# Spectral filter on one core: row-group float32 products in place of split bfloat16 products, with fewer energy and peak steps

## The chip, the cores and the metric

The kernel runs on one core of one Trainium2 chip. The metric is the device time of one execution in microseconds, the median of the runs shown. Engines are named as the profile names them: PE (TensorE; PEld is its loading of stationary operands), DVE (VectorE), ACT (ScalarE), POOL (GpSimd), SP (SyncE, which issues all transfers here).

## What is computed

Input `x` is (16, 256, 128, 128) in float32. For each of 16 batches, 256 channels are projected to 16 modes, each mode is transformed by a 2-D FFT, a gain map is derived from the angular distribution of the magnitudes, the spectrum is multiplied by it, transformed back, expanded to 256 channels and added to `x`.

```python
x_proj = jnp.einsum('mc,bchw->bmhw', w_in, x)
fs = jnp.fft.fftshift(jnp.fft.fft2(x_proj, norm='ortho'), axes=(-2, -1))
mag_avg = jnp.abs(fs).mean(axis=1)
energy = segment_sum(mag_avg * high_mask, bin_idx, 180)      # by angle
es = 0.25 * left + 0.5 * energy + 0.25 * right
is_peak = (es > es.mean()) & (es > roll(es, 1)) & (es > roll(es, -1))
topv, topi = jax.lax.top_k(where(is_peak, es, -inf), 2)
...
gain = 1.2 near a peak's angle (15 degrees), 0.8 elsewhere above the radius, 1 below it
x_enh = jnp.fft.ifft2(jnp.fft.ifftshift(fs * gain, ...)).real
return x + jnp.einsum('cm,bmhw->bchw', w_out, x_enh)
```

## The kernel before, in words

All work is written out by hand, engine by engine, with semaphores between engines; no scheduler changes the order. A batch is 16 tiles of 8 image rows (`TILES`, `ROWS`), each 1 MB in and 1 MB out. A tile lies in one of 22 slots in SBUF (`SLOTS`), in which the result is added in place and from which it is stored; so 6 tiles of the next batch can be loaded (`SPARE`) while a whole batch waits.

**SP** (`load`, L331; `store`, L336) issues, for batch b, the loads of tiles 0 to 5, then alternates: the store of the old batch's tile t-5, the load of tile t, to tile 15, and then the old batch's last six stores. It works in order: a load waits until the store that frees its slot has landed, a store until its tile has been added, and what is queued behind waits too.

**A batch goes through these stages.** `stream(old, new)` does two things side by side: it expands and adds the old batch's tiles, and projects the new batch's. `project` (L381) is 8 products of 32 stationary columns, four column groups of the array at a time; ACT copies (L561), `turn_tile` transposes (L392), ACT writes (L571), DVE folds rows for the second half of the tiles (L729, L730). Then `transform`: L483 and L492 on PE, squares and square roots on ACT (L614, L621), sums of squares and copies of the spectrum on DVE (L768, L774). `sum_modes` (L503) adds 16 modes with an identity as the stationary operand. `sum_bins` (L517) sums magnitudes by angle, and L525 adds the four bands and spreads the energies over all partitions. `direct` on DVE (L801 to L868) splits the magnitudes into bfloat16 parts, later smooths, finds two peaks and makes and applies the gain. PE meanwhile projects the next batch's tiles 0 and 1 (`AHEAD`) if they have landed, and goes on to `back` (L532), whose results ACT and DVE copy (L642, L873).

**The expansion before.** PE makes two tiles' filtered rows in PSUM (`filter_rows`, L415). ACT, DVE and POOL split them into three bfloat16 parts (L578, L742, L744, L666). For each half tile (a unit, 32 in a batch) `pick_terms` (L427) gathers 8 terms of parts with 12 products by 0/1 matrices, ACT copies them as bfloat16 (L585), and `expand` (L441) makes 256 channels with two products of 512 columns. DVE adds (L735). So float32 accuracy is kept with bfloat16 products. There are two PSUM buffers for the result.

`keep_warm` (L398) issues products whose results nobody reads, at points where PE would otherwise be idle.

## Time and profile before

| | |
|---|---|
| median of 3 runs | 1620.03 us (1618.14 to 1623.46) |
| the profiled execution | 1633.37 us |
| its span, first to last instruction | 1631.6 us |
| mean granted PE clock | 0.983 of 2.4 GHz |
| PE busy, share of the span | 90% |
| DVE, ACT, POOL busy | 65%, 40%, 5% |
| DMA of tiles, share of 16 engines' span | 85.9% |
| HBM read and written | 269.5 MB and 268.4 MB |

The times in the rows further down are microseconds from the start of the span, unless marked ns. A busy share is an average over stages with different limits, and matmuls are pipelined, so a busy PE is not PE at its peak. Some rows of matmuls can be missing from a trace.

### The profile page before, as it was taken

The page shows a single profiled execution, that of the slowest core. Times are in us where ns is not written, and L with a number is a line of the kernel's source. Part 1 is how long each engine was busy: PE and PEld are TensorE (multiplying, and loading weights), DVE is VectorE, ACT ScalarE, POOL GpSimd, SP SyncE. Part 2 cuts the span into 40 slices and gives each one's busy share as a digit, 9 for nine tenths or more (in the row PEclk, how much of TensorE's full clock was granted, in tenths as well). Part 3 has the DMA queues.
Part 4 walks back from the last instruction along what each step waited for, and adds up shares of the span by engine and source line. Part 5 has one row for each costly group of instructions (what it writes and reads, how often), then busy time and mean ns, then how long its engine had stood idle before and what let it go on. Part 6 is the DMA issues. An engine that isn't in the chain of part 4 may idle for free.

```text
span 1631.6 us, 40162 instructions
## 1 busy us (share of the span) xinstructions
PE 1466.3 (90%) x17172; PEld 1086.3 (67%) x17360; DVE 1058.1 (65%) x1890; ACT 660.5 (40%) x1473; POOL 75.3 (5%) x116
## 2 busy tenths in 40 slices
PE   5799897999989999898999989899899998989977
PEld 1476775767767666676767767676676766767665
DVE  7377574766756666575765766567576675757667
ACT  1334343443534434343443534344244343534433
POOL 0000000000000000000000000000000000000000
PEclk9999999999999999999999999999999999999999
DMA  9649799697997979899697997969979797997938
GB/s 343 250 152 385 310 366 358 256 394 304 382 384 290 396 263 385 333 352 396 252 381 283 390 392 269 389 261 410 356 288 393 285 378 314 378 383 260 397 138 353
DMA packets 140832, 540.52 MB, mean 331 GB/s; under 512 B 8944, under 2 KB 9456, under 8 KB 140656
## 3 DMA queue, kind: packets, MB, share of 16 engines
q1 hardware_dynamic: 140656, 537.95, 85.9%
q8 instruction: 138, 2.26, 0.5%
q14 instruction: 38, 0.31, 0.0%
HBM read 269.48 MB, written 268.44 MB: 330 GB/s over the span
## 4 chain that ended last, share of the span: by engine, by line
PE 53%; DMA 30%; DVE 10%; ACT 3%; issue 2%; SPq 1%; DVEq 0%
DMA out<-x_slots 18%; PE ps L427 14%; DMA x_slots<-in_x 12%; PE ps L381 10%; PE ps L441 9%; PE ps L415 6%; PE ps L532 4%; PE ps L398 3%; PE ps L483 3%; PE ps L392 2%; DVE x_slots L735 2%; DVE spectrum L873 1%; PE ps L492 1%; ACT room L614 1%; DVE spectrum L774 1%
## 5 line engine op out<-in xcount | busy, mean ns | idle before, releaser
L735 DVE TENSOR_TENSOR x_slots<-ps,x_slots 128x1024 f32<-128x1024 f32 x512 | 617.9, 1220 | 165.1 <-PE ps L441 155.8
L427 PEld LDWEIGHTS ps<-room,pick 128*128 128x128 fp8e4 x6144 | 384.2, 98 | 114.2
L427 PE MATMUL ps<-room,pick 128*128 128x128 bf16 x6144 | 423.8, 219 | 0.0
L585 ACT CAST room<-ps 128x512 bf16<-128x512 f32 x512 | 299.6, 585 | 306.5 <-PE ps L427 305.2
L381 PE MATMUL ps<-x_slots,w_in_sb 128*32 128x256 f32 x4096 | 289.6, 402 | 68.7 <-DMA x_slots<-in_x 50.2
L441 PE MATMUL ps<-room,w_terms 128*128 128x512 bf16 x836 | 264.9, 380 | 21.2 <-issue 10.4
L561 ACT COPY projected<-ps 128x256 f32<-128x256 f32 x256 | 95.3, 372 | 303.4 <-PE ps L381 303.4
L381 PEld LDWEIGHTS ps<-x_slots,w_in_sb 128*32 128x32 f32 x4096 | 111.1, 112 | 159.5 <-DMA x_slots<-in_x 65.3
L398 PE MATMUL ps<-w_terms 128*128 128x256 bf16 x1440 | 193.9, 275 | 0.0
L398 PEld LDWEIGHTS ps<-w_terms 128*128 128x128 bf16 x1440 | 137.0, 99 | 31.9 <-issue 12.8
L415 PE MATMUL ps<-mats_sb,spectrum 128*128 128x128 f32 x1024 | 143.5, 282 | 14.1 <-DVE spectrum L873 10.6
L666 POOL TENSOR_TENSOR room<-room 128x256 bf16<-128x256 f32 x112 | 75.0, 670 | 1541.1 <-DVE room L744 1541.1
L441 PEld LDWEIGHTS ps<-room,w_terms 128*128 128x128 bf16 x1024 | 78.4, 97 | 89.9 <-issue 46.7
L415 PEld LDWEIGHTS ps<-mats_sb,spectrum 128*128 128x128 f32 x1024 | 124.3, 191 | 20.3 <-DVE spectrum L873 13.9
L392 PE MATMUL ps<-mats_sb,projected 128*128 128x128 f32 x512 | 107.9, 294 | 15.1 <-ACT projected L561 15.1
L742 DVE TENSOR_TENSOR room<-ps,room 128x256 f32<-128x256 f32 x128 | 54.3, 424 | 94.3 <-ACT room L578 90.2
L729 DVE TENSOR_TENSOR image<-image,late_rows 128x128 f32<-128x128 f32 x128 | 37.2, 291 | 98.8 <-ACT late_rows L571 98.8
L768 DVE TENSOR_TENSOR room<-room 128x260 f32<-128x260 f32 x64 | 27.1, 423 | 102.7 <-ACT room L614 102.7
L392 PEld LDWEIGHTS ps<-mats_sb,projected 128*128 128x128 f32 x512 | 53.6, 146 | 50.4 <-ACT projected L561 50.3
L578 ACT CAST room<-ps 128x256 bf16<-128x256 f32 x128 | 47.6, 372 | 82.0 <-PE ps L415 82.0
L532 PE MATMUL ps<-mats_sb,spectrum 128*128 128x128 f32 x512 | 63.0, 282 | 16.5 <-DVE spectrum L868 16.5
L483 PE MATMUL ps<-mats_sb,image 128*64 128x130 f32 x1024 | 69.3, 300 | 9.0 <-DVE image L730 9.0
(77 smaller groups left out, 973.3 us busy)
## 6 DMA issues: line engine op xcount, KB each, us to landing
x_slots<-in_x SPq DMA_DIRECT2D x256, 1024.0 KB, 8.7
out<-x_slots SPq DMA_DIRECT2D x256, 1024.0 KB, 10.0
mats_sb<-in_mats SPq DMA_DIRECT2D x1, 609.5 KB, 4.3
x_slots<-in_w_out_t SPq DMA_DIRECT2D x8, 16.0 KB, 5.5
x_slots<-in_bin_numbers SPq DMA_DIRECT2D x1, 90.0 KB, 3.3
theta_sb<-in_theta SPq DMA_DIRECT2D x1, 65.0 KB, 3.9
x_slots<-in_bins SPq DMA_DIRECT2D x1, 65.0 KB, 3.6
swing_sb<-in_swing SPq DMA_DIRECT2D x1, 32.5 KB, 3.2
```

Of the source, the lines that this page charges most:

```text
L381: mm = nc.tensor.matmul(pj[BAND * j:BAND * j + BAND, :], w_in_sb[:, k, :], xs[:, b.slot(t), k, 2 * W * rows:2 * W * rows + 2 * W], start=( ...
L392: mm = nc.tensor.transpose(tr[:, to, :], pc[:, W * r:W * r + W], matrix["ident"])
L398: nc.tensor.matmul(ps[:, bank, 0:C], w_terms[:, 0:P], w_terms[:], start=True, stop=True, skip_group_check=True)
L415: mm = nc.tensor.matmul(yp[:, W * i:W * i + W], turned[:, at:at + P], table, start=(sine == 0), stop=(sine == 1), skip_group_check=True)
L427: mm = nc.tensor.matmul(terms[u % 2][:, W * r:W * r + W], pick[:, part, stands, :], y_parts[pair % 2][:, part, W * i:W * i + W], start=(pa ...
L441: mm = nc.tensor.matmul(expanded[u % 2][:, k, :], w_terms[:, P * k:P * k + P], stack[u % 2], start=True, stop=True, skip_group_check=True)
L483: mm = nc.tensor.matmul(half[g][64 * d:64 * d + 64, m // 2, place], xt[:, MG * g + m, 64 * d:64 * d + 64], table, start=True, stop=True, t ...
L532: mm = nc.tensor.matmul(back_h[g][:, m, :], spectrum[:, MG * g + m, 1:1 + P], matrix["back_h"], start=True, stop=True, skip_group_check=True)
L561: nc.scalar.copy(pc[:], pj).then_inc(pc_copied, 1)
L585: nc.scalar.copy(stack[u % 2], terms[u % 2]).then_inc(stacked, 1)
L666: nc.gpsimd.tensor_tensor(part[:, 2, :], y_rest, part[:, 1, :], ALU.subtract).then_inc(y_split, 1)
L735: nc.vector.tensor_tensor(rows, expanded[u % 2], rows, ALU.add).then_inc(added, 1)
```

## The change

It does five things.

- **Expansion.** The filtered rows stay float32. `filter_rows` makes a block of 32 image rows at once (4 blocks, 8 products each) into one PSUM bank, so that the rows' 16 modes lie on 32-partition groups; ACT copies a block to SBUF (`copy_rows`). A pair (tile, half of the channels) is two float32 products of 512 columns with 32 active rows each, at two row groups of the array (`tile_position=(BAND * g, 0)`), straight from the weights in float32. 32 pairs in a batch, in the order `ORDER`, three PSUM buffers. The splits on ACT, DVE and POOL, `pick_terms` and the bfloat16 terms are gone.
- **Sum of the modes.** 16 products of 65 columns onto one sum in place of 8 of 130 onto two, which DVE added.
- **Smoothing.** Four products with shifted operands add up the smoothed energies in PSUM, in place of one product and two DVE steps.
- **Spectrum copies** of groups 2 and 3 on DVE come behind the magnitude parts.
- **Peaks and gain.** Fewer DVE steps: the radius mask becomes a per-point threshold, and the constant factor of the gain moves into the back-transform tables.

`keep_warm` counts change too: 12 to 2 ahead of `back`, 8 to 6 ahead of the bins, 4 ahead of each of the first six pairs.

```diff
+WARM_PAIRS = 6
-UNITS = 2 * TILES
-UROWS = ROWS // 2
-PAIRS = TILES // 2
-PAIR_AT = {2 * pair - 2: pair for pair in range(2, PAIRS)}
+PAIRS = 2 * TILES
+BLOCKS = 4
+BLOCK_AT = {2: 1, 6: 2, 10: 3}
+ORDER = [(0, 0), (0, 1), (1, 0), (1, 1)] + [
+    (t + i, k) for t in range(2, TILES, 2) for k in range(NK) for i in range(2)]
+DONE = [max(n for n, (tile, _) in enumerate(ORDER) if tile == t) + 1 for t in range(TILES)]
...
             def store(b, t):
-                sp.wait_ge(added, b.at(UNITS, 2 * t + 2))
+                sp.wait_ge(added, b.at(PAIRS, DONE[t]))
...
+            def expand(b, n):
+
+                t, k = ORDER[n]
+                block = t // BLOCK_TILES
+                pe.wait_ge(y_copied, b.at(BLOCKS, block + 1))
+                if n >= 3:
+                    pe.wait_ge(added, b.at(PAIRS, n - 2))
+                if n < WARM_PAIRS:
+                    keep_warm(4, 2 * (n % 3))
+                for i in range(2):
+                    chunk = 2 * (t % BLOCK_TILES) + i
+                    stands = 2 * BANDS - 1 - chunk if block >= BLOCKS // 2 else chunk
+                    g, e = stands % BANDS, stands // BANDS
+                    rows = slice(BAND * g, BAND * g + BAND)
+                    mm = nc.tensor.matmul(expanded[n % 3][:, i, :], w_out_sb[rows, e, P * k:P * k + P],
+                                          y_sb[block % 2][rows, :], start=True, stop=True,
+                                          tile_position=(BAND * g, 0), skip_group_check=True)
                 mm.then_inc(ex_ready, 1)
...
                 if old:
-                    keep_warm(10, 7)
+                    keep_warm(10, 5)
                     filter_rows(old, 0)
-                    keep_warm(10, 7)
-                    filter_rows(old, 1)
-
-                    pe.wait_ge(y_split, old.at(PAIRS, 1))
-                    keep_warm(1, 7)
-                    pick_terms(old, 0)
+                    keep_warm(4, 5)
...
+                for s in range(TILES + lead + 1 if new else TILES):
+                    if new and ahead <= s - lead - 1 < TILES:
+                        turn_tile(new, s - lead - 1)
+                    if old and s < TILES:
+                        expand(old, 2 * s)
+                        expand(old, 2 * s + 1)
+                        if s in BLOCK_AT:
+                            filter_rows(old, BLOCK_AT[s])
+                    if new and ahead <= s - lead < TILES:
+                        if s - lead in WARM_BEFORE:
+                            keep_warm(WARM_BEFORE[s - lead])
+                        project(new, s - lead)
...
                     pe.wait_ge(rooted, b.at(GROUPS, g + 1))
-                    for m in range(0, MG, 2):
-                        mm = nc.tensor.matmul(mag_sums, matrix["ident"], roots[g % 2][:, HW_ * m:HW_ * m + 2 * HW_],
-                                              start=(g == 0 and m == 0), stop=(g == GROUPS - 1 and m == MG - 2),
+                    for m in range(MG):
+                        mm = nc.tensor.matmul(mag_sums, matrix["ident"], roots[g % 2][:, HW_ * m:HW_ * m + HW_],
+                                              start=(g == 0 and m == 0), stop=(g == GROUPS - 1 and m == MG - 1),
...
-                keep_warm(4, 1)
+                keep_warm(3, 3)
                 pe.wait_ge(energy_copied, b.at(2, 2))
-                nc.tensor.matmul(e_bcast, matrix["gather"], energy[:], start=True, stop=True).then_inc(bcast_ready, 1)
+                for n, shift in enumerate((0, 1, 1, 2)):
+                    mm = nc.tensor.matmul(es_ps, matrix["gather"], energy[:, shift:shift + NBINS],
+                                          start=(n == 0), stop=(n == 3))
+                mm.then_inc(bcast_ready, 1)
+                pe.wait_ge(z_copied, b.at(2 * GROUPS, 2 * GROUPS))
...
-                    keep_warm(12)
+                    keep_warm(2)
                     back(b.before())
...
-                keep_warm(8, 1)
+                keep_warm(6, 1)
                 sum_bins(b)
...
+            def copy_rows(b, block):
+                act.wait_ge(y_ready, b.at(BLOCKS, block + 1))
...
+                nc.scalar.copy(y_sb[block % 2].rearrange("p (i n) -> p i n", i=CHUNK), yp).then_inc(y_copied, 1)
...
-                for g in range(GROUPS - 2, GROUPS):
-                    copy_spectrum(g)
...
-                link(nc.vector.tensor_reduce(mag, mag_sums.rearrange("p (i k) -> p k i", i=2), AX_X, ALU.add))
...
                 nc.vector.tensor_tensor(part[:, 2], rest, part[:, 1], ALU.subtract).then_inc(parts_ready, 1)
+                for g in range(GROUPS - 2, GROUPS):
+                    copy_spectrum(g)
...
-                link(nc.vector.tensor_copy(e_all, e_bcast))
-
-                link(nc.vector.scalar_tensor_tensor(out=smooth_a, in0=e_all[:, 1:181], scalar=2.0,
-                                                    in1=e_all[:, 0:180], op0=ALU.mult, op1=ALU.add))
...
-                link(nc.vector.tensor_scalar(inside, near[:, 1], -NEAR2 * FAR2, None, ALU.is_ge))
-                link(nc.vector.scalar_tensor_tensor(out=both, in0=near[:, 0], scalar=-NEAR2 * FAR2, in1=inside,
-                                                    op0=ALU.is_ge, op1=ALU.add))
-
-                link(nc.vector.scalar_tensor_tensor(out=scaled, in0=both, scalar=1.0, in1=swing_sb[:],
-                                                    op0=ALU.subtract, op1=ALU.mult))
-                link(nc.vector.tensor_scalar(gain[:], scaled, 1.0, None, ALU.add))
+                link(nc.vector.tensor_tensor(inside, near, reach_sb[:], ALU.is_ge))
+                link(nc.vector.scalar_tensor_tensor(out=gain[:], in0=inside[:, 0], scalar=GAIN_BASE, in1=inside[:, 1],
+                                                    op0=ALU.add, op1=ALU.add))
```

The line numbers of the changed kernel differ: projection L365, transposes L376, warm-up L382, filter L397, pairs L415, transform L453 and L462, modes L473, bins L487, energies L496, back transform L506.

**PE, from the back transform to the first products of the expansion, before** (L532 back transform, L398 warm-up, L415 filter, L427 picking, L441 expansion):

```order
L532 MATMUL ps<-mats_sb,spectrum 128x128 x16
L398 MATMUL ps<-w_terms 128x256 x10
L415 MATMUL ps<-mats_sb,spectrum 128x128 x4
L398 MATMUL ps<-w_terms 128x256 x10
L415 MATMUL ps<-mats_sb,spectrum 128x128 x4
L398 MATMUL ps<-w_terms 128x256
L427 MATMUL ps<-room,pick 128x128 x24
L441 MATMUL ps<-room,w_terms 128x512 x2
L427 MATMUL ps<-room,pick 128x128 x12
```

and now:

```order
L506 MATMUL ps<-mats_sb,spectrum 128x128 x16
L382 MATMUL ps<-mats_sb 128x256 x10
L397 MATMUL ps<-mats_sb,spectrum 128x128 x8
L382 MATMUL ps<-mats_sb 128x256 x8
L415 MATMUL ps<-room,w_out_sb 128x512 x2
L382 MATMUL ps<-mats_sb 128x256 x4
L415 MATMUL ps<-room,w_out_sb 128x512 x2
L382 MATMUL ps<-mats_sb 128x256 x4
L415 MATMUL ps<-room,w_out_sb 128x512 x2
```

The second pair of tiles' filter products and the picking products no longer stand ahead of the first expansion products; warm-up products stand ahead of each of them. A row of the changed kernel's L415 is one pair.

**PE, the last three projections' surroundings in a stream, before** (L381 is the projection, of tile 14 and, last, of tile 15; L392 the transposes):

```order
L427 MATMUL ps<-room,pick 128x128 x12
L398 MATMUL ps<-w_terms 128x256 x12
L381 MATMUL ps<-x_slots,w_in_sb 32x256 x8
L441 MATMUL ps<-room,w_terms 128x512 x2
L392 MATMUL ps<-mats_sb,projected 128x128 x2
L441 MATMUL ps<-room,w_terms 128x512 x2
L398 MATMUL ps<-w_terms 128x256 x4
L381 MATMUL ps<-x_slots,w_in_sb 32x256 x8
```

and now (L365 is the projection, L376 the transposes):

```order
L376 MATMUL ps<-mats_sb,projected 128x128 x2
L415 MATMUL ps<-room,w_out_sb 128x512 x4
L382 MATMUL ps<-mats_sb 128x256 x12
L365 MATMUL ps<-x_slots,w_in_sb 32x256 x8
L376 MATMUL ps<-mats_sb,projected 128x128 x2
L382 MATMUL ps<-mats_sb 128x256 x4
L365 MATMUL ps<-x_slots,w_in_sb 32x256 x8
```

Behind the projection of tile 14 stood four products of 512 columns ahead of the warm-up and tile 15; now only the transposes and the warm-up stand there.

**DVE, from the last spectrum copies to the smoothing, before** (L774 the copies, L801 the reduction, L804 to L807 the magnitude parts, L810 the energies' copy):

```order
L774 COPY spectrum<-ps 128x4x65 x2
L768 TENSOR_TENSOR room<-room 128x260 x2
L774 COPY spectrum<-ps 128x4x65 x4
L801 TENSOR_REDUCE room<-ps 128x65
L804 CAST magnitude_parts<-room 128x65
L805 TENSOR_TENSOR room<-room,magnitude_parts 128x65
L806 CAST magnitude_parts<-room 128x65
L807 TENSOR_TENSOR magnitude_parts<-room,magnitude_parts 128x65
L810 COPY room<-ps 128x182
```

and now (L679 the copies, L711 to L714 the parts, L719 and L720 the first steps behind the energies):

```order
L679 COPY spectrum<-ps 128x4x65 x2
L685 TENSOR_TENSOR room<-room 128x260 x2
L711 CAST magnitude_parts<-ps 128x65
L712 TENSOR_TENSOR room<-ps,magnitude_parts 128x65
L713 CAST magnitude_parts<-room 128x65
L714 TENSOR_TENSOR magnitude_parts<-room,magnitude_parts 128x65
L679 COPY spectrum<-ps 128x4x65 x4
L719 COPY room<-ps 128x1
L720 COPY room<-ps 128x1
```

The last four copies stand behind the parts, and the reduction is gone.

## Rows read from the trace of the kernel before

**Rows 1.** Stage table of one batch: stretch, its length, busy time by engine, PEclk, DMA share, GB/s

```profile
657.50:686.60 29.10, 25.36 (x303) 20.14 (x304) 15.15 (x53) 9.32 (x25) 0.00 (x0) 1.00 1.02 412
686.60:695.80 9.20, 8.09 (x93) 6.89 (x92) 5.67 (x10) 4.50 (x8) 0.67 (x1) 1.00 0.06 22
695.80:706.00 10.20, 10.09 (x127) 7.60 (x127) 8.20 (x10) 4.91 (x10) 0.67 (x1) 1.00 0.89 263
706.00:747.00 41.00, 40.25 (x506) 28.75 (x515) 29.98 (x40) 20.18 (x45) 3.35 (x5) 1.00 1.02 416
...
751.00:754.80 3.80, 1.68 (x13) 0.80 (x15) 2.76 (x4) 0.67 (x2) 0.00 (x0) 1.00 1.02 405
```

**Rows 2.** Timeline of SP's queue, 690 to 760: start, length, line, transfer, count

```profile
695.79 2.65 SPq L336 DMA_DIRECT2D out<-x_slots  x2
700.70 0.38 SPq L331 DMA_DIRECT2D x_slots<-in_x  x1
701.78 0.37 SPq L336 DMA_DIRECT2D out<-x_slots  x1
```

**Rows 3.** The chain that ended last, in order of time: start, length, what

```profile
680.56 1.97 PE ps L398 x18
...
713.00 1.00 PE ps L381 x16
...
721.01 1.00 PE ps L381 x16
722.01 0.54 PE ps L441 x2
...
726.98 0.43 PE ps L441 x2
...
754.76 1.11 PE ps L381 x16
...
758.01 6.09 PE ps L483 x64
...
1546.20 3.77 PE ps L483 x64
```

**Rows 4.** Timeline, sum of the modes to gain: start, length, engine, line, operation

```profile
1458.66 1.05 PE L503 MATMUL ps<-room,mats_sb 128*128 128x130 f32 x8
...
1459.90 1.43 DVE L774 COPY spectrum<-ps 128x260 f32<-128x260 f32 x4
...
1461.25 0.29 DVE L801 TENSOR_REDUCE room<-ps 128x65 f32<-128x130 f32 x1
...
1464.97 0.35 DVE L810 COPY room<-ps 128x182 f32<-128x182 f32 x1 [2.35 <-PE ps L525]
...
1467.64 0.34 DVE L830 MAX8 top<-room 128x8 f32<-128x180 f32 x1
...
1470.43 0.20 DVE L843 TENSOR_SCALAR room<-room 128x65 f32<-128x65 f32 x1
...
1471.41 0.23 DVE L853 TENSOR_TENSOR spectrum<-spectrum,gain 128x64 f32<-128x64 f32 x1
```

**Rows 5.** Loads of stationary float32 columns by line: ns min/median/max, first and last start

```profile
L381 PEld LDWEIGHTS ps<-x_slots,w_in_sb x4096: 106/110/178, 11.7 to 1543.7; 128*32 128x32 f32 x196
...
L483 PEld LDWEIGHTS ps<-mats_sb,image x1024: 132/137/232, 69.0 to 1549.6; 128*64 128x64 f32 x171
...
L532 PEld LDWEIGHTS ps<-mats_sb,spectrum x512: 186/192/333, 90.4 to 1573.0; 128*128 128x128 f32 x171
```

**Rows 6.** Timeline, first filter products, first adds, and one projection of a tile

```profile
688.07 1.16 PE L415 MATMUL ps<-mats_sb,spectrum 128*128 128x128 f32 x8 [0.88 <-DVE spectrum L873]
...
693.41 4.62 DVE L735 TENSOR_TENSOR x_slots<-ps,x_slots 128x1024 f32<-128x1024 f32 x4 [0.91 <-PE ps L441]
...
1467.45 1.07 PE L381 MATMUL ps<-x_slots,w_in_sb 128*32 128x256 f32 x16
```

**Rows 7.** Page, costliest groups: busy us, mean ns of one, idle before

```profile
L585 ACT CAST room<-ps 128x512 bf16<-128x512 f32 x512 | 299.6, 585 | 306.5 <-PE ps L427 305.2
```

**Rows 8.** Timeline of SP's queue, last batch, 1578 to 1632

```profile
1583.07 42.20 SPq L336 DMA_DIRECT2D out<-x_slots  x16
```

More of the change, by code:

```diff
@@ L203, in spectral_filter @@
         room = sb("room", [P, 7 * GW])
[L204 to L207 removed]
+        y_sb = [room[:, 512 * s:512 * s + 512] for s in range(2)]
         parts = sb("magnitude_parts", [P, PARTS * HW_ + BAND - PARTS], BF16)
@@ L404, in filter_rows @@
                     pe.wait_ge(v_copied, b.at(GROUPS, GROUPS))
                 else:
-                    pe.wait_ge(y_rested, b.at(PAIRS, pair))
-                for i in range(2):
-                    t = 2 * pair + i
-                    above = min(t, TILES - 1 - t)
+                    pe.wait_ge(y_copied, b.at(BLOCKS, block))
+                late = block >= BLOCKS // 2
+                half_block = BLOCKS - 1 - block if late else block
+                for i in range(CHUNK):
+                    rows = CHUNK - 1 - i if late else i
@@ L412, in filter_rows @@
                     for sine in range(2):
-                        table = matrix["back_w" if not sine else "sine_back_w" if t < TILES // 2 else "late_sine_back_w"]
-                        at = P * (TILES // 2 * sine + above)
-                        mm = nc.tensor.matmul(yp[:, W * i:W * i + W], turned[:, at:at + P], table,
+                        table = matrix["back_w" if not sine else "late_sine_back_w" if late else "sine_back_w"]
+                        mm = nc.tensor.matmul(yp[:, i, :], turned_rows[:, sine, half_block, rows, :], table,
@@ L658, in _ @@
             stream(Batch(B - 1), None)
-        @block.gpsimd
-        def _(pool):
-            def split(b, pair):
-                pool.wait_ge(y_middle, b.at(PAIRS, pair + 1))
-                part = y_parts[pair % 2]
-                nc.gpsimd.tensor_tensor(part[:, 2, :], y_rest, part[:, 1, :], ALU.subtract).then_inc(y_split, 1)
-            def step(b):
-                for pair in range(1, PAIRS):
-                    split(b.before(), pair)
-            for number in range(1, B):
-                step(Batch(number))
-            for pair in range(1, PAIRS):
-                split(Batch(B - 1), pair)
         @block.vector
@@ L751, in stream, with add @@
-                if old:
-                    take_high(0)
-                    take_high(1)
-                lead, ahead = (LEAD, AHEAD) if old else (0, 0)
-                for s in range(max(TILES + lead, TILES + 1) if new else TILES + 1):
-                    if old and 1 <= s <= TILES:
-                        add(2 * s - 1)
-                    if old and s in PAIR_AT:
-                        take_high(PAIR_AT[s])
+                def add(n):
+                    dve.wait_ge(ex_ready, old.at(PAIRS, n + 1))
+                    t, k = ORDER[n]
+                    rows = xs[:, old.slot(t), k, :].rearrange("p (i n) -> p i n", i=2)
+                    nc.vector.tensor_tensor(rows, expanded[n % 3], rows, ALU.add).then_inc(added, 1)
@@ L760, in stream, with copy_spectrum @@
+                lead, ahead = (LEAD, AHEAD) if old else (0, 0)
+                for s in range(TILES + lead + 1 if new else TILES):
                     if old and s < TILES:
                         add(2 * s)
-                    if new and TILES // 2 <= s - lead < TILES:
-                        fold(s - lead)
+                        add(2 * s + 1)
+                    if new and TILES // 2 <= s - lead - 1 < TILES:
+                        fold(s - lead - 1)
+            def copy_spectrum(g):
+                for c in range(2):
+                    nc.vector.tensor_copy(spectrum[:, MG * g:MG * g + MG, HW_ * c:HW_ * c + HW_],
+                                          spec[g][:, c]).then_inc(z_copied, 1)
@@ L769, in add_squares @@
                                             ALU.add).then_inc(squares_added, 1)
-                def copy_spectrum(g):
-                    for c in range(2):
-                        nc.vector.tensor_copy(spectrum[:, MG * g:MG * g + MG, HW_ * c:HW_ * c + HW_],
-                                              spec[g][:, c]).then_inc(z_copied, 1)
                 for g in range(GROUPS):
```

230 lines of the change are left out of this document (69 added, 161 removed).

## The prediction

> **What bounds the kernel now.** I read the stage table of one batch first, then SP's queue, then the chain, and last the stretches in which the change works. The stage table [rows 1] shows the DMA rings full (1.02 busy, 412 and 416 GB/s) for 29.1 and 41 us of a batch and empty (0.06) for 9.2 us, from 686.6 to 695.8. So the time is a loop of two parts. Part B is transfer: from the first store of the old batch (695.79 [rows 2]) to the landing of the new batch's tile 15 (its projection starts at 754.76 [rows 3]), 59 us. A load and a store of 1.05 MB each take 5.0 us at 416 GB/s; TensorE needs 4.0 a tile (713.00 to 721.01 is two tiles), works ahead until it has caught up, and then waits. Part A is computation: from there through transform, energies, peaks, gains, back transform and first rows to the first add and the first store. The rings have 12 transfers to do under it and run dry before it ends. **A microsecond less in A is a microsecond less per batch; work taken off TensorE in B is worth nothing.** The 90% busy of TensorE misleads: most of the 6144 row-picking products that go were in B.
>
> **The profiled execution** took 1633.4 us, with a span of 1631.6; the median of the runs is 1620.0. I sum differences on the profiled one and take them off the median.
>
> **The change, part by part** (per batch, on A).
>
> *Sum of the modes.* Before, 16 records of 130 columns, 0.111 us apart (8 took 1.05, of which 0.27 is the tail) [rows 4]; now 32 of 65 columns. Streaming 65 columns would take half, 0.056. But each record first loads 128 stationary columns, and float32 loads last 110, 137 and 192 ns for 32, 64 and 128 columns [rows 5]: 0.85 ns a column, about 0.11 us of pure loading for 128. Bounds: 0.056 apart if loads don't limit, 0.111 if they do. I take 0.11, since no row shows a float32 load of 128 columns come sooner after another. Then the last of 32 starts at 1458.66 + 31 x 0.11 = 1462.07 and ends 0.22 later, and the cast of L804 starts at 1462.3 in place of 1461.58 (1461.25, 0.29 and the hand-over): **+0.7**. At the other bound the square root of the last group sets it and the cast starts near 1461.15: -0.4.
>
> *Spectra copied later, reduction gone.* The four copies (1459.90, 1.43 us) and the reduction [rows 4] were the last wait ahead of the cast. They leave, but the products above are late in their place: no further gain. The copies now run where VectorE idles 2.35 ahead of L810 [rows 4], hidden; without that cover they would cost 1.4.
>
> *Smoothing and peaks.* TensorE does four products of 180 columns for one of 182: six records more, 0.15 each by their columns, +0.9. VectorE: from the first step behind them to the MAX it took 2.67 (1464.97 to 1467.64) [rows 4]. Now two one-element copies (0.2), the sum with its accumulator (0.4) and three steps of 0.36 to 0.44 by the steps that were there: 1.8, so -0.85. Together **+0.1**. Behind the peaks one wide step stands for two narrow ones and one of two last steps goes too: 1470.43 to 1471.41 was 0.98 [rows 4], now 0.31 + 0.26: **-0.4**. This stretch of A: +0.4.
>
> *Warm-up products ahead of the back transform*, 18 to 8. They cost only where the load of the next batch's tile 1 came late and VectorE was ready first: six pieces of the chain like 680.56 [rows 3]. The ten that go are 1.1 us, and VectorE's +0.4 is hidden there too; I put 0.5 a piece. Stretch in all: 16 x 0.4 - 3 = **+3.4 us**. Bounds: -18 (loads don't limit) and +7.
>
> *First rows to first store.* Before, 5.34 from the filter (688.07) to the first add (693.41), and adds 1.16 apart [rows 6]. Now: 16 filter records 0.111 apart with their tail, 2.05; ScalarE's 512 columns, 0.59 [rows 7]; four warm-up products, 0.11 each by 680.56, with their start 0.65; the first pair; 0.1 of handing over. A pair is four records of 512 columns in two row groups. Four column groups did run side by side: 16 records of 256 columns in 1.07 [rows 6], so 0.2 a set of four. I take two row groups as side by side too, since that row is the nearest: 2 x 0.43 + 0.17 of tail. First add 4.4 after the filter starts, 0.9 sooner. The second pair comes 1.45 later (0.86, warm-up 0.44, changes of tiling 0.15), where adds were 1.16 apart; the store needs two adds: 0.25 lost. **-0.65 x 16 = -10.4 us.** Bounds: -0.9 a batch if the second pair overlaps more, +1.1 to +1.7 if the two groups run one after the other.
>
> A change of tiling costs 0.11 by the trace: behind the projection two products of L441 take 0.54 in the chain, elsewhere 0.43 [rows 3]. The Trainium skill (TensorEngine Tiling (Array Packing), Key Properties) says that a change of tiling mode drains TensorE. By that rule each change would cost a record's whole tail, 0.17 to 0.27; with four of them ahead of the first store that is some 0.3 a batch, and the forecast would be 1619. I keep the measured 0.11.
>
> *In the stream* VectorE drops its splits, POOL all it had, ScalarE 32 casts, TensorE about 1 us a tile: nothing, DMA needs 5.0. But the third store comes later behind the first, 8.7 us, where it was 6.0 (695.79, 701.78) [rows 2]: pairs 4 and 5 wait on warm-up, and eight filter products stand ahead of pair 6. Until then the rings moved 263 GB/s, not 415 [rows 1], with six transfers issued; I cost it at nothing, bounds 0 and +2.6 a batch.
>
> *Last batch.* Its 16 stores were issued over 42.2 us [rows 8], paced by adds. Now VectorE's adds need 2.4 a tile and the ring 2.6 (1.05 MB at some 400 GB/s): **-2.5 us**, bounds 0 and -5.
>
> *Clock.* In six of 15 batches the transform was long, as 6.09 at 758.01 against 3.77 [rows 3]: the granted clock was 1.2 GHz there and 2.4 GHz in the others. Ahead of it TensorE had awaited tile 15, busy 1.68 of 3.8 us [rows 1]. The change takes four 512-column products (0.54 + 0.43, about 0.9 us) out of exactly that wait and puts nothing there. I take 1.5 such batches more, at 2.3 us each (6.09 less 3.77): **+3.5 us**. Bounds: none more, or all 15, nine more.
>
> Sum: 3.4 - 10.4 - 2.5 + 3.5 = -6.0 us: **1614 us**.
>
> **Rivals.**
> - *Column loads don't bind* (faster). The sum of modes then gains 0.4 where I charge 0.7: 16 x -1.15 = -18, **1596**. For: no row has a float32 record of under 128 columns with a full load. Against: the slope of the three loads.
> - *The clock falls in every batch* (slower). Place: the wait for tile 15; price 2.3 a batch. Without its clock term the forecast is at -9.5, so four batches more cancel the change and from seven on it is slower. With nine: -9.5 + 20.7, **1631**. For: 0.9 us less work in a wait that already cost the clock six times. Against: nine batches held with little more work.
> - *The third store is late and the ring starves* (slower): half of the 2.6 in 15 batches, +20: **1634**. Against: the ring was slow there with six transfers issued.
> - *The row groups don't run side by side* (slower). A pair is 1.71; the first store comes 1.7 later than forecast, 27 us; the last stream takes 16 x (3.4 + 0.5) = 62 for 42.2, +22: **1663**. Against: column groups do overlap.
> - *B gives back what A gains*, as transfers started earlier meet the same slow stretch: **1620**.
>
> The Trainium skill (TensorE: Matmul & The Clock Gate, Measured speedup vs the span model) has four row tiles of 512 columns at 3.07 times one; by it two pairs take an estimated 1.11 us, which lies between my figure for overlapping neighbours and for one pair after the other. No run here shows it.
>
> **How the numbers follow.** This kernel can be told from no change at about 0.3%, 4.9 us. Forecast 0.40 (its own spread of some 8 us puts 0.24 faster, 0.14 within, 0.02 slower); loads don't bind 0.18; clock 0.16; third store 0.10; no overlap 0.06; given back 0.10. Faster 0.24 + 0.18 = 0.42, same 0.14 + 0.10 = 0.24, slower 0.34. The range runs from the first rival with the better end of the last batch, 1592, to the slower rivals and 6 us of their spread, 1640; the missing overlap and the tails of the others, under 0.2, are outside.
>
> **What the profile of the changed kernel would show.** Mode products 0.11 apart and the cast 3.6 after the first of them; spectrum copies done before the smoothing; first add 4.4 after the filter starts; pairs 1.45 apart for six pairs; third store 8.7 behind the first and part B still near 59; seven or eight long transforms. I am wrong if a pair's four records take 1.7 us, if mode products stand 0.06 apart, if B moves by over 1 us, or if over ten transforms are long.

## The result and the profile after

The changed kernel takes 1692.1 us (median of 4 runs, 1678.45 to 1699.11) where the kernel before took 1621.74 beside it: a ratio of 1.042, 95% interval 1.034 to 1.051. The forecast was 1614 us with a range up to 1640. It was wrong, in sign and in size.

The profiled execution has a span of 1697.3 us, 65.7 more than before. Cut at the first store and at tile 15's projection, as in the prediction:

| per profiled execution | before | after | difference |
|---|---|---|---|
| part A, tile 15's projection to first store, mean of 16 | 39.07 us | 39.73 us | +0.66 x 16 = +10.6 |
| part B, first store to tile 15's projection, mean of 15 | 59.47 us | 63.01 us | +3.54 x 15 = +53.1 |
| ahead of the first cycle, and behind the last first store | 66.0, 48.5 us | 66.8, 49.7 us | +2.0 |
| transforms at 1.2 GHz | 6 of 15 | 11 of 15 | |

So the time went into part B, which the prediction had counted at nothing. The stage table of one batch, columns as in [rows 1] (after the length: busy us and count of PE, PEld, DVE, ACT and POOL, then PEclk, DMA share, GB/s):

```profile
681.50:712.90 31.40, 28.98 (x310) 23.30 (x311) 13.58 (x45) 9.24 (x25) 0.00 (x0) 0.89 1.00 387
712.90:721.80 8.90, 7.79 (x52) 4.42 (x49) 4.02 (x4) 2.18 (x3) 0.00 (x0) 1.00 0.02 8
721.80:733.00 11.20, 10.71 (x80) 4.99 (x82) 7.27 (x7) 1.34 (x3) 0.00 (x0) 1.00 0.85 312
733.00:737.60 4.60, 3.61 (x44) 1.38 (x44) 3.92 (x4) 1.13 (x3) 0.00 (x0) 1.00 0.91 227
737.60:780.00 42.40, 34.08 (x284) 14.58 (x284) 23.98 (x29) 8.38 (x21) 0.00 (x0) 0.84 0.99 367
780.00:784.40 4.40, 3.60 (x38) 2.05 (x35) 3.04 (x6) 0.76 (x2) 0.00 (x0) 1.00 0.92 290
```

Read the last two columns. The longest stretch has the engines of the DMA rings 0.99 busy, yet 367 GB/s where before had 416 at 1.02 [rows 1]: the rings are not idle, their packets take longer. TensorE has less to do (34.08 of 42.4), and its granted clock is 0.84 of 2.4 GHz in this stretch. SP's queue in the same batch:

```profile
721.85 3.59 SPq L319 DMA_DIRECT2D out<-x_slots  x2
725.86 1.76 SPq L314 DMA_DIRECT2D x_slots<-in_x  x1
731.29 0.37 SPq L319 DMA_DIRECT2D out<-x_slots  x1
731.71 0.47 SPq L314 DMA_DIRECT2D x_slots<-in_x  x1
732.42 0.80 SPq L319 DMA_DIRECT2D out<-x_slots  x1
736.58 0.38 SPq L314 DMA_DIRECT2D x_slots<-in_x  x1
```

The third store goes at 731.29, 9.44 us behind the first (before: 5.99 [rows 2]). The next load stands behind it on SP, though its slot is free. What makes it late is in the chain of the same batch:

```profile
714.55 2.06 PE ps L397 x16
716.63 0.59 ACT room L552
717.28 0.61 PE ps L382 x4
717.89 1.06 PE ps L415 x4
718.94 0.54 PE ps L382 x4
719.49 1.06 PE ps L415 x4
...
725.35 0.55 PE ps L382 x4
725.89 1.06 PE ps L415 x4
726.95 1.98 PE ps L397 x16
728.93 1.07 PE ps L415 x8
730.00 1.04 PE ps L365 x16
```

Six pairs of 1.06 us, each with 0.54 of warm-ups ahead of it: 1.60 apart. Then 1.98 us of the second block's filter, and only behind it the pair that the third store needs. The row with x8 is two pairs, in four row groups, in the 1.07 us that one pair takes.

The steps of part A, from the timeline (start, length, engine, line, operation):

```profile
694.30 3.68 PE L473 MATMUL ps<-room,mats_sb 128*128 128x65 f32 x32
698.01 0.27 DVE L711 CAST magnitude_parts<-ps 128x65 bf16<-128x65 f32 x1 [2.39 <-PE ps L473]
698.99 1.42 DVE L679 COPY spectrum<-ps 128x260 f32<-128x260 f32 x4
702.38 0.16 DVE L719 COPY room<-ps 128x1 f32<-128x1 f32 x1 [1.96 <-PE ps L496]
...
704.16 0.35 DVE L730 MAX8 top<-room 128x8 f32<-128x180 f32 x1
718.99 1.23 DVE L666 TENSOR_TENSOR x_slots<-ps,x_slots 128x1024 f32<-128x1024 f32 x1 [4.50 <-PE ps L415]
720.59 1.22 DVE L666 TENSOR_TENSOR x_slots<-ps,x_slots 128x1024 f32<-128x1024 f32 x1 [0.38 <-PE ps L415]
```

**What is inside part B.** A packet of 4 KB takes 0.159 us in the undisturbed stretches of every trace here. I worked out from the packet records how much longer than 0.160 us the packets took, summed and divided by the 16 engines ("stretched"), and how long the engines had nothing ("empty"), in us per batch:

| kernel | part B | empty | stretched | 0-11 us behind the first store | 11-20 | 20-50 | 50 to end |
|---|---|---|---|---|---|---|---|
| before | 59.47 | 1.09 | 5.45 | 2.43 | 0.22 | 1.02 | 1.77 |
| changed | 63.01 | 2.34 | 7.46 | 1.10 | 2.09 | 2.27 | 2.00 |

Of the 3.54 us, 1.25 is empty ring and 2.01 is stretched packets; the rest I can't assign.

### The profile page after: what moved, and what is told of

It is laid out like the page before. It is cut to its first block, busy times and chain, and to the rows that moved or that the text cites. A ratio compares the mean times of both kernels' runs of the same rounds, so it can differ in the third digit from the quotient of the medians.

```text
span 1697.3 us, 29218 instructions
## 1 busy us (share of the span) xinstructions
PE 1404.8 (83%) x12666; PEld 803.5 (47%) x12666; DVE 927.0 (55%) x1493; ACT 369.7 (22%) x897; POOL 0.2 (0%) x4
## 4 chain that ended last, share of the span: by engine, by line
PE 46%; DMA 38%; DVE 9%; ACT 5%; issue 1%; SPq 1%; DVEq 0%
DMA out<-x_slots 29%; PE ps L415 11%; DMA x_slots<-in_x 9%; PE ps L365 6%; PE ps L397 5%; PE ps L453 4%; PE ps L382 4%; PE ps L506 4%; PE ps L462 3%; PE ps L473 3%; PE ps L376 3%; DVE x_slots L666 2%; ACT projected L535 2%; ACT spectrum L606 2%; PE ps L496 1%
## 5 line engine op out<-in xcount | busy, mean ns | idle before, releaser
L365 PE MATMUL ps<-x_slots,w_in_sb 128*32 128x256 f32 x4096 | 310.2, 425 | 113.8 <-DMA x_slots<-in_x 95.3
L415 PE MATMUL ps<-room,w_out_sb 32*128 32x512 f32 x2048 | 377.6, 684 | 1.7 <-DVE x_slots L666 1.7
L365 PEld LDWEIGHTS ps<-x_slots,w_in_sb 128*32 128x32 f32 x4096 | 115.5, 117 | 308.5 <-DMA x_slots<-in_x 142.2
L382 PE MATMUL ps<-mats_sb 128*128 128x256 bf16 x1514 | 226.8, 285 | 3.8 <-ACT room L552 3.8
L376 PE MATMUL ps<-mats_sb,projected 128*128 128x128 f32 x512 | 123.8, 327 | 111.1 <-ACT projected L535 111.1
L382 PEld LDWEIGHTS ps<-mats_sb 128*128 128x128 bf16 x1514 | 138.8, 101 | 133.4 <-issue 105.5
L376 PEld LDWEIGHTS ps<-mats_sb,projected 128*128 128x128 f32 x512 | 55.5, 152 | 243.8 <-ACT projected L535 243.8
L397 PEld LDWEIGHTS ps<-mats_sb,spectrum 128*128 128x128 f32 x1024 | 119.1, 191 | 54.9 <-issue 36.4
L397 PE MATMUL ps<-mats_sb,spectrum 128*128 128x128 f32 x1024 | 131.3, 281 | 14.0 <-ACT spectrum L606 13.1
L415 PEld LDWEIGHTS ps<-room,w_out_sb 32*128 32x128 f32 x2048 | 102.0, 194 | 73.1 <-issue 69.5
L552 ACT COPY room<-ps 128x512 f32<-128x512 f32 x64 | 37.5, 585 | 321.3 <-PE ps L397 321.3
L453 PE MATMUL ps<-mats_sb,image 128*64 128x130 f32 x1024 | 78.9, 327 | 7.4 <-DVE image L660 7.4
L453 PEld LDWEIGHTS ps<-mats_sb,image 128*64 128x64 f32 x1024 | 75.0, 170 | 14.1 <-DVE image L660 14.1
L506 PE MATMUL ps<-mats_sb,spectrum 128*128 128x128 f32 x512 | 64.1, 285 | 19.6 <-DVE spectrum L762 19.6
L506 PEld LDWEIGHTS ps<-mats_sb,spectrum 128*128 128x128 f32 x512 | 61.3, 199 | 23.5 <-DVE spectrum L762 16.8
L545 ACT COPY late_rows<-ps 128x128 f32<-128x128 f32 x128 | 49.7, 388 | 87.5 <-PE ps L376 68.4
L545 ACT COPY image<-ps 128x128 f32<-128x128 f32 x128 | 48.9, 382 | 69.7 <-PE ps L376 69.7
L462 PE MATMUL ps<-image,mats_sb 128*128 128x260 f32 x256 | 61.1, 389 | 0.0
```

Source lines behind the costliest of these rows:

```text
L365: mm = nc.tensor.matmul(pj[BAND * j:BAND * j + BAND, :], w_in_sb[:, k, :], xs[:, b.slot(t), k, 2 * W * rows:2 * W * rows + 2 * W], start=( ...
L376: mm = nc.tensor.transpose(tr[:, to, :], pc[:, W * r:W * r + W], matrix["ident"])
L382: nc.tensor.matmul(ps[:, bank, 0:C], idle[:, 0:P], idle, start=True, stop=True, skip_group_check=True)
L397: mm = nc.tensor.matmul(yp[:, i, :], turned_rows[:, sine, half_block, rows, :], table, start=(sine == 0), stop=(sine == 1), skip_group_che ...
L415: mm = nc.tensor.matmul(expanded[n % 3][:, i, :], w_out_sb[rows, e, P * k:P * k + P], y_sb[block % 2][rows, :], start=True, stop=True, til ...
L453: mm = nc.tensor.matmul(half[g][64 * d:64 * d + 64, m // 2, place], xt[:, MG * g + m, 64 * d:64 * d + 64], table, start=True, stop=True, t ...
```

## Experiments

Times of the kernel before beside each call were 1616.4 to 1622.6 us; ratios are against it. "Third store at" is the mean distance from the first store in the profiled execution.

**e1, filter of block 1 moved.**

```diff
-BLOCK_AT = {2: 1, 6: 2, 10: 3}
+BLOCK_AT = {3: 1, 6: 2, 10: 3}
```

> The second block's filter moves from ahead of the seventh pair to behind the eighth. The third store should fall from 9.4 us behind the first to about 7.3. Theory 1 (the ring runs dry because the third store is late, and that is the 3.6 us a batch between the first store and tile 15's projection): 2.05 us x 15 less, about 30 us, so near 1662 us. Rival (the stretch is longer for another reason: the memory's slow stretch, or TensorE's own pace in the stream): under 8 us less.

1670.6 us (ratio 1.035, 1.027 to 1.042), 21 less than the changed kernel. Third store at 7.5, part B 61.05: 1.96 less for 1.9 us of earlier store. The fall that theory 1 expects is there, a little short in the medians.

**e2, and the pairs in plain order of tiles.**

```diff
-ORDER = [(0, 0), (0, 1), (1, 0), (1, 1)] + [
-    (t + i, k) for t in range(2, TILES, 2) for k in range(NK) for i in range(2)]
+ORDER = [(t, k) for t in range(TILES) for k in range(NK)]
```

> As the run before, and the pairs in plain order of tiles, so that the third store needs six pairs and not seven. The third store at about 6.4 us behind the first. Theory 1: 3 us x 15 less than the changed kernel, about 45 us, so near 1647 us, and if neighbouring pairs of one tile run at the same row groups' pace nothing is lost. Rival: under 8 us less, or more time since pairs follow one another in another order of row groups.

1674.5 us (1.035, 1.028 to 1.041). A miss: the third store is at 6.4, but part B is back at 63.3, and the fifth store comes at 16.9 us instead of 15.5. Two pairs of one tile use the same row groups and follow each other, as the chain of one batch shows:

```profile
747.56 1.92 PE ps L414 x8
749.48 1.05 PE ps L364 x16
750.54 0.38 ACT projected L534
750.97 0.44 PE ps L375 x2
751.41 1.92 PE ps L414 x8
```

Two pairs (L414 here) take 1.92 us instead of 1.07, a tile 3.85, and this goes on without a wait for a transfer up to the projection of tile 15. In 8 of 15 batches there is no wait for that load either, and part B is 63.1 us in all of these: TensorE's own stream ends it. So this run tells nothing on what the third store costs.

**e3, no warm-ups ahead of pairs.** `WARM_PAIRS = 0`.

> The four warm-up products ahead of each of the first six pairs are gone. If they are what spaces the pairs at 1.60 us, the adds should stand about 1.22 us apart (VectorE's own 1.22), the first store 0.8 us earlier and the third 1.9 us earlier behind it: 12 + 28 = 40 us less by theory 1, near 1652 us; 12 us less by the rival. If the clock needs them, the granted clock falls in the ramp and the pairs take twice as long: over 10 us more.

1662.0 us (1.026, 1.020 to 1.033), 30 less. First add 0.55 sooner, first store 0.47 sooner behind it (2.38 for 2.85), third at 8.1, part B 62.1. The warm-ups did cost, at both places. The clock did not fall ahead of the first store, but behind it it did: in 8 of 15 batches the granted clock was at 1.2 GHz for part of the next 8 us, where the changed kernel has 2.4 GHz in all of them. So the warm-ups were of some use, and the gain is what is left after that.

**e4, 20 warm-ups for 4 ahead of tile 15's projection.** `WARM_BEFORE = {13: 8, 14: 12, 15: 20}`.

> 20 warm-up products instead of 4 ahead of tile 15's projection (1.7 us more of busy TensorE in the wait for that load). If the idle wait is what drops the clock ahead of the transform in 11 batches, most of these are gone: 8 x 2.4 = 19 us less, and up to 1.7 us more in the four batches whose last gap was 2.7 to 3.1 us, so near 1678 us. If the falls come from another place, no change or 5 us more. Nothing changes between the first store and tile 15.

1681.9 us (1.040, 1.034 to 1.047). No transform at 1.2 GHz is left (0 of 15 for 11), part A is 1.36 us shorter, part B the same (62.9). The median fell by 10 us and the profiled span by 20: the last batch took 2.3 us longer and the start 1.5. In 11 of 15 batches TensorE no longer waits for tile 15: the warm-ups end part B there.

**e5, the kernel before with its third store late.** In `expand`, ahead of the products:

```diff
+                if u == 4:
+                    keep_warm(32, 0)
```

> The kernel before, with 32 warm-up products (3.4 us of TensorE) ahead of the fifth unit, so that its third store comes about 9.4 us behind the first, as in the changed kernel, and nothing else changes. Theory 1 (a late third store alone makes the 3.6 us: 1.2 us of empty ring and, through it, 2 us of stretched packets): the stretch from the first store to tile 15's projection grows by 3 to 4 us, about 50 us in all, near 1670 us. Rival (what is stretched comes from the changed kernel's work beside the transfers, row-group products and whole-row adds): only the empty part, 1.2 us x 15, near 1638 us. If the ring takes the delay up: under 5 us.

1674.1 us (1.035, 1.026 to 1.044), 51 more than the kernel before, which holds none of the change. In its profiled run (the fastest of its four) the third store is at 8.8, empty ring 1.25 and stretched 7.30 us a batch, 2.36 of it between 20 and 50 us, where the kernel before has 1.02. Part B is 61.57 us for 59.47. In five of its 15 batches TensorE's stream, lengthened by the 3.4 us, ends part B at 60.3 us; in the other ten TensorE waits for tile 15's load, and part B is 62.2 us. So in ten of 15 it is the transfers that are late, by more than the added work alone would make it.

**e6 and e7, filter moved and no warm-ups; and 16 warm-ups ahead of tile 15.**

> The changed kernel with the second block's filter behind the eighth pair and no warm-ups ahead of the first six pairs: stores at 0, 2.4, about 6.1 and 7.5 us, nearly as before the change. Theory 1: the stretch from the first store to tile 15's projection comes back to about 59.5 us, 3.5 us x 15 = 52 us less than the changed kernel, and 0.8 x 16 = 12 us less ahead of the first store: near 1630 us. Rival: the packets stay stretched (over 61 us), near 1652 us.

> As the run before, and 16 warm-ups instead of 4 ahead of tile 15's projection. Under the reading that the idle wait for that load drops the clock in 9 to 11 batches, 2.4 us each: 15 to 20 us less than the run before, and 1.3 us more in the few batches whose load came early; near 1615 us by theory 1.

e6: 1648.1 us (1.016, 1.003 to 1.029; single runs from 1634.6 to 1664.4). e7: 1631.0 us (1.006, 1.002 to 1.010, 10 runs). Stores at 0, 2.3, 5.7, 7.7 us. Each edit gave time, 61 us together, but part B stays at 60.5 and 60.9: the rival of e6 holds for the last 1 to 2 us.

**e8, the kernel before with 16 warm-ups ahead of tile 15.**

> The kernel before with 16 warm-ups instead of 4 ahead of tile 15's projection. Its 4 to 6 long transforms at 2.3 us should go: 9 to 14 us less, and 1.3 us more in batches whose last gap was about 3 us (two of them): near 1611 us. No change if other batches lose as much.

1611.3 us (0.995, 0.991 to 0.998, 10 runs), the best version here. No long transform, part B 58.5. In nine of 15 batches TensorE doesn't wait for tile 15, so part B ends with the warm-ups there, and the transfers alone might have ended it sooner. Between 20 and 50 us behind the first store of one batch, e7 and e8 stand against each other like this (columns as in [rows 1]; e7 first, then e8):

```profile
1008.40:1038.40 30.00, 22.40 (x220) 9.49 (x216) 18.41 (x23) 7.01 (x18) 0.00 (x0) 0.93 1.01 373
```

```profile
995.10:1025.10 30.00, 30.00 (x383) 21.02 (x381) 22.58 (x32) 14.90 (x34) 2.01 (x3) 1.00 1.03 418
```

Both have full rings; e7 moves 373 GB/s, e8 418.

**e9, the ramp of e7 slowed to that of before.**

```diff
-                if n < WARM_PAIRS:
-                    keep_warm(4, 2 * (n % 3))
+                if n in (6, 7):
+                    keep_warm(4 if n == 6 else 15, 2 * (n % 3))
```

> The run with the filter moved, no warm-ups ahead of pairs and 16 ahead of tile 15's projection, and now 4 and 15 warm-ups ahead of the seventh and eighth pair, so that its first four stores come at 0, 2.3, 6.1 and 8.9 us as in the kernel before. That run's stretch from the first store to tile 15's projection was 60.9 us with 7.0 us of stretched packets, where the kernel before with the same warm-ups had 58.5 and 4.9. If the instants of the first stores decide how the packets fare, the stretch falls to about 59 us: 30 us less than that run, near 1605 us. If it is the changed kernel's own work beside the transfers (row-group products, whole-row adds), or the later stores, the stretch stays over 60.5 us: within 8 us of 1631 us.

1654.9 us (1.023, 1.018 to 1.028): 24 worse, not better. The edit missed its aim: the third store is at 6.4, but the fourth at 9.8 and the fifth at 18.0 for 16.0. It shows once more that lateness costs, and tells nothing on the 2 us that are left.

**e10 and e11, the kernel before with the delay elsewhere, and with half of it.** `u == 12` with 32 products, and `u == 4` with 16.

> The kernel before with the same 32 warm-ups as in the run with the late third store, but ahead of the thirteenth unit, the first of tile 6. In the trace of before, that tile's rows are added 5.0 us ahead of its store's issue, so the queue has slack. Theory 1 (a delay costs only where the ring has nothing behind it): no change, within 6 us of the kernel before. Rival (3.4 us more of TensorE in the batch cost 3.4 us wherever they stand): 50 us more.

> The kernel before with 16 warm-ups (1.7 us) ahead of the fifth unit: third store at 7.7 us behind the first. If the loss grows with the delay (50 us for 3.3 us), about 26 us more, near 1648 us. If the first 1.5 us are free, since the ring still holds packets: under 8 us more.

e10: 1633.8 us (1.010, 1.005 to 1.016). 17 us more, where the same 3.4 us of TensorE cost 51 ahead of the third store. The packets are not stretched more than before (0.69 us between 20 and 50 us, for 1.02), so "no change" missed for another reason, which the end of the chain shows ahead of a tile 15:

```profile
752.77 1.00 PE ps L381 x16
753.77 0.54 PE ps L443 x2
754.31 0.39 PE ps L392 x2
754.70 0.43 PE ps L443 x2
755.14 0.44 PE ps L398 x4
755.57 1.04 PE ps L381 x16
```

TensorE's instructions follow each other without a wait up to the projection of tile 15: its old stream, not the load, ends part B there. So it is in 13 of 15 batches: the kernel before has under 3.4 us of slack at that place. The 17 us are also a net figure. With TensorE busy up to tile 15, none of the 15 transforms is long, as in e8 and unlike the kernel before with 6; against e8 (ratios 1.010 and 0.995) the delay costs some 25 us. e11: 1637.9 us (1.013, 1.006 to 1.019), 21 to 22 more with 26 expected. The third store is at 7.1 and not at 7.7, 1.0 us later than before. So the cost grows with the delay, and no free part shows.

**e12, tile 7's load ahead of the third store.** The two are exchanged on SP for t == 7.

> The changed kernel with tile 7's load ahead of the third store on the SP queue, so that it isn't held up by the late rows: load at about 7 us behind the first store instead of 9.9, third store at 9.4 as now. If what costs is that the ring has nothing to do while the third store is late, 1 to 2 us a batch come back, 15 to 30 us less than 1692 us. If the later transfers go by the third store, no change.

1717.4 us (1.061, 1.055 to 1.067), 25 worse. The load goes at 8.5, not at 7, and its packets now stand ahead of the third store's, so the slot of tile 2 comes free late and the load of tile 8 goes at 18.3 us instead of 14.9. Exchanging the two doesn't help while the store itself is late.

**e13 to e15, transfers alone at three sets of instants.**

```diff
+READY = [0, 2.3, 6.0, 8.8, 13.3, 16.8, 21.3, 24.9, ...]
+READY = [0, 3.2, 9.4, 10.5, 15.4, 16.6, 23.4, 24.5, ...]
+READY = [0, 2.3, 5.6, 6.8, 13.9, 15.0, 21.9, 23.0, ...]
```

> Transfers alone: the same loads and stores in the same order on SP, and no work but filler on VectorE that lets each store go at a fixed time, 37.9 us behind the last load and then at the instants at which the kernel before has its tiles' rows added (0, 2.3, 6.0, 8.8, 13.3, 16.8 us ...). The reference isn't computed: the output is a copy of the input. The stretch from the first store to tile 15's load landing is the measure. If the instants of the stores decide (theory 1), about 58.5 us here; if the engines' work beside the transfers stretches packets, less than in the kernel before, 55 to 57 us, and the same in all three runs of this kind.

> The same with the changed kernel's instants (0, 3.2, 9.4, 10.5, 15.4, 16.6, 23.4 us ...). Theory 1 (the instants alone stretch the packets): about 3.5 us a batch more than with the instants of before, 50 us in all. Rival (the changed kernel's row-group products and whole-row adds do it): at most the empty ring's 1.2 us a batch more, 18 us.

> The same with the instants of the changed kernel with its filter moved and without its warm-ups (0, 2.3, 5.6, 6.8, 13.9, 15.0, 21.9 us ...), whose stretch was 60.9 us where the kernel before, warmed ahead of tile 15 in the same way, had 58.5. If these 2.3 us come from the instants too: 30 us more than with the instants of before. If they come from the changed kernel's work: within 5 us of them.

e13 1568.9 us (1567.74 to 1571.58), e14 1590.8 (1588.26 to 1596.3), e15 1568.9 (1567.84 to 1573.84). The changed kernel's instants cost 22 us by themselves, 1.36 us a batch, some 0.6 of it empty ring and 0.8 stretched packets, nearly all within 20 us of the first store. VectorE's filler writes to PSUM and touches no tile. In e14, from 1, 11 and 20 us behind the first store of one batch (here the columns after the length are DVE, POOL, PEclk, DMA share, GB/s):

```profile
953.50:963.50 10.00, 10.00 (x10) 0.00 (x0) 1.00 0.94 332
963.50:972.50 9.00, 9.00 (x8) 0.00 (x0) 1.00 1.01 330
972.50:1002.50 30.00, 30.00 (x28) 0.00 (x0) 1.00 1.02 421
```

and in e13:

```profile
938.70:948.70 10.00, 10.00 (x10) 0.00 (x0) 1.00 0.98 303
948.70:957.70 9.00, 9.00 (x7) 0.00 (x0) 1.00 1.03 422
957.70:987.70 30.00, 29.92 (x26) 0.00 (x0) 1.00 1.02 421
```

Two things are to be seen. The slow packets of e14's second row (330 GB/s for 422) are there with no engine at work but VectorE, whose filler is the same in e13: that part is the instants'. And the third row is at 421 GB/s in both (0.15 and 0.03 us stretched), where the kernels had 367 to 418: that part is not. The mended instants cost nothing (e15), so the 2.3 us between e7 and e8 don't come from the instants alone.

**e16, e7 with the mode sum as before**, eight products of 130 columns and the reduction.

> The run with the filter moved, no warm-ups ahead of pairs and 16 ahead of tile 15's projection, with the mode sum as before the change: eight products of 130 columns and a sum of the two halves on VectorE. The trace of that run has 4.87 us from the first mode product to the first bin product, the kernel before 4.02. If the sixteen products of 65 columns are what takes the 0.85 us: 16 x 0.85 = 14 us less than 1631 us, near 1617 us. If the extra VectorE step eats it: no change.

1626.8 us (1.003, 0.999 to 1.006, 10 runs), 4 less than e7 where 14 were expected, and not clear of the noise (e7 had 1.006, 1.002 to 1.010). The step itself answers: from the first mode product to the first bin product 4.03 us for 4.89, part A 0.67 shorter. Part B was 0.4 longer in the profiled run, which takes most of it back.

**e17 and e18, e15 with VectorE's adds, and with TensorE's products.**

> The transfers alone at the mended instants, plus VectorE's 32 whole-row adds a batch on the tiles' rows (of zeros from PSUM, so that the output stays a copy of the input; the reference isn't computed). Without them 1568.9 us, with 0.03 us of stretched packets between 20 and 50 us behind the first store, where the mended kernel has 2.3. If VectorE's reading and writing of the rows is what stretches the packets there, 1 to 2 us a batch more: 1585 to 1600 us. If not, within 5 us of 1569.

> The transfers alone at the mended instants, plus TensorE's eight projection products on each tile as it lands, and four row-group products of 512 float32 columns behind them (results thrown away; the reference isn't computed). If TensorE's reading of the rows or its row-group products stretch the packets, 1 to 2 us a batch more than 1568.9: 1585 to 1600 us, the stretch showing between 20 and 50 us. If not, within 5 us, and what stretches them is neither this nor the adds alone.

e17: 1569.9 us (1567.38 to 1574.55), 0.03 us stretched between 20 and 50: VectorE's adds on the rows are not it. e18: 1731.4 us. Its time can't be used: TensorE gets to tile 15 late, behind the products for the tiles ahead of it, and the filler starts after that. Between 20 and 50 us 0.59 us is stretched for 0.03, a quarter of e7's 2.26. TensorE's work may have a part in it; with the products at other times than in e7 this isn't shown further.

## Why the prediction was wrong, step by step

- **The step that failed** is "In the stream": the third store 8.7 us behind the first "I cost at nothing, bounds 0 and +2.6 a batch". The mechanism was named and the store was even later, 9.44, but the price was 3.5 us a batch, 53 us, more than the upper bound. I had reasoned that until the third store the rings moved only 263 GB/s anyway with six transfers issued. That misreads [rows 1]: the row runs from 695.8 to 706, and the third store is at 701.78. Cut there, the trace of before has

```profile
695.80:701.80 6.00, 5.95 (x75) 4.43 (x74) 5.21 (x6) 2.95 (x6) 0.67 (x1) 1.00 0.87 340
701.80:706.00 4.20, 4.14 (x54) 3.17 (x53) 3.00 (x4) 1.96 (x5) 0.00 (x0) 1.00 0.91 152
```

The ring had work up to the third store, apart from the first microsecond, and the slow part stood behind it. It isn't slack that a later store can use, but comes in addition: the slow stretch of some 4 us came at 6 to 10 us in the kernel before and at 12 to 16 us in the changed one, while the empty ring came at 3 to 5 in the changed one, where before had none. e1, e3 and e6 give part of it back by making the store early; e5 makes it in a kernel without the change, +51 us. e13 and e14 give the share of the instants alone, 22 us. The other 31 of the 53 us don't appear without the engines' work, and why is open (see the end of this list).
- **Mode sum** +0.7 a batch: measured +0.85 (4.87 for 4.02 us to the bin products), and the products stand 0.11 apart as I took it; e16 undoes it. The rival in which loads don't bind is refuted.
- **Smoothing and peaks** +0.1 and -0.4: bins to back transform took 9.55 us at best for 9.92, so -0.37 for -0.3. Right, as were the spectra: they are copied (698.99, 1.42 us) long before L719.
- **First rows**: first add 4.44 us after the filter (718.99 less 714.55), forecast 4.4: right. The pairs stand 1.60 apart, forecast 1.45; the 0.15 is in the pair, 1.06 for 0.86. The first store so comes 0.47 later behind the first add, not 0.25.
- Together part A in a batch at full clock is 37.91 us for 37.85, where I had it 0.25 shorter. 16 x 0.3 = 5 us.
- **Clock** +3.5 us with 1.5 more transforms at 1.2 GHz: five more came, 12 us. The place and the price (some 2.4 us each) were right, the count wrong. Of the last 4 us ahead of tile 15's projection TensorE was busy 2.04 before and 1.60 now (means of 15), not even 0.9 less, so the count isn't explained by how much emptier the wait became, and its cause stays open. I also missed that the clock falls earlier: between 20 and 12 us ahead of tile 15 it is at 0.50 to 0.79 in all 15 batches, where before it was at 1.00 in all. That costs nothing that shows, since the load ends part B in 14 of 15. e4, e7 and e8 take all of them but one away by filling that wait.
- **Last batch** -2.5 us: the stores are issued over 40.4 us for 42.2, near what I forecast, but the execution ends 49.7 us behind the first issue for 48.5: +1.2. The ring is empty for some 3 us between the second and third store, and from there on it sets the end.
- **Row groups** run side by side, as forecast. The Trainium skill (TensorE: Matmul & The Clock Gate, Measured speedup vs the span model) made two pairs an estimated 1.11 us; the row with x8 has 1.07, so the trace agrees. Its rule that a change of tiling drains TensorE (TensorEngine Tiling (Array Packing), Key Properties), which I had set aside for 0.11 us, is nearer for the change out of row groups: a pair alone takes 1.06 us where its columns take 0.86, 0.2 for the way out, and the warm-ups ahead of it 0.55 for 0.43 on the way in. In e2 two pairs behind each other take 1.92, twice 0.86 and the same 0.2 once.
- **Open:** what stretches packets between 20 and 50 us behind the first store, 2.3 us a batch in the changed kernel and in e7, 0.6 in e8. It needs the engines' work (0.03 to 0.14 us of it in e13 to e15), VectorE's adds alone don't make it (e17), and a quarter of it came with TensorE's products (e18). It isn't the clock: behind the first store the clock fell in six of e7's batches, and their part B is 60.2 us for 61.3 in the other nine. It isn't the changed code's alone: e5, before's code with a late store, has 2.4. Which instructions it goes with isn't shown. ScalarE's work and all engines together weren't tried.

## What to carry to other kernels

When a phase is bound by transfers, price the first few microseconds after its first transfer with care: nothing is queued behind them yet, and 3.4 us of delay ahead of the third store cost 51 us in 15 batches, while the same delay four tiles later cost 17, or some 25 against a kernel with as few long transforms (e8). An engine that gets faster in a transfer-bound phase gives no time back but leaves a longer wait at its end, and on TensorE that wait was followed by transforms at 1.2 GHz. Warm-up products in that wait took them away, which was the one clear gain here (e8, 0.5%). And a stretch in which the rings are slow isn't slack: look whether they are empty or their packets are long before counting a later transfer at nothing.

## What the runs showed of the hardware

- With stores and loads mixed, packets of 4 KB took 0.28 to 0.49 us in the mean instead of 0.159 for about 4 us of a batch, at a place that moved with the instants of the first transfers. It is so with no engine at work but VectorE's filler, too (2.4 us a batch in e13). The rings are shown as about 0.9 busy then.
- With the engines at work there were further slow stretches in mid-stream at full rings, 373 for 421 GB/s over 30 us.
- Four row groups of float32 products ran beside each other: eight records of 512 columns in 1.07 us, as long as four records in two groups behind warm-up products. The same eight records on two row groups took 1.92 us (e2).
